# A transformer block with soft-routed experts: weights on two queues, other orders at the fill and at the couples' end

## The edit

The loads of Wv are issued by ScalarE's queue instead of SyncE's, ahead of the first power. TensorE does the third position rows, two fills (three before) and the first couple's turn ahead of b1's turns and of the wait for the projection weights. At the couples' end the dispatch turn of couple 5 goes between the two weighings, one small fill goes ahead of the last output projection, and the norm and logits of the last couple go ahead of the dispatch softmax of the couple before it; VectorE adds the attention of couple 6 before the last masks. ScalarE loads the Gelu table after the last slots. In the first expert group VectorE copies the ahead weights into slot 0 behind the two bias additions.

```diff
+        def load_projection(queue, n, w):
+            load_rows(queue, lambda j: w_a[:, j, n * D:(n + 1) * D], lambda q: w_b[q, n * D:(n + 1) * D], w, wqkv_loaded)
...
-            for n, w in enumerate((wq, wk, wv)):
-                load_rows(sp, lambda j: w_a[:, j, n * D:(n + 1) * D], lambda q: w_b[q, n * D:(n + 1) * D], w, wqkv_loaded)
+            load_projection(sp, 0, wq)
+            load_projection(sp, 1, wk)
...
+            pe.wait_ge(emb_used, 1)
+            position_rows(2)
+            keep_busy(3, 4 * P, 2)
+            turn_xa(0)
             pe.wait_ge(b1_loaded, 16)
             for t in range(KT2):
                 ins = turn(pe, psum[:, XB + 1, t * NE:(t + 1) * NE], b1_sb[0:NE, t:F:KT2], NE)
             ins.then_inc(b1_turned, 1)
             pe.wait_ge(wqkv_loaded, 16 * 12)
             pe.wait_ge(pad_ready, 1)
-
-            pe.wait_ge(emb_used, 1)
-            position_rows(2)
-            keep_busy(3, 4 * P, 3)
-            turn_xa(0)
...
             weigh(LAST, 0)
+            turn_dispatch(LAST - 2)
             weigh(LAST, 1)
             turn_y(LAST, 0)
             turn_y(LAST, 1)
-            turn_dispatch(LAST - 2)
             slots(LAST - 2)
             turn_yn(LAST)
+            keep_busy(3, 2 * P)
             project_out(LAST)
             turn_xn(LAST - 1)
             logits(LAST - 1)
-            keep_busy(3, 4 * P)
-            turn_dispatch(LAST - 1)
-            slots(LAST - 1)
+            keep_busy(3, 4 * P, 2)
             turn_xn(LAST)
             keep_busy(3, 2 * P)
             logits(LAST)
-            keep_busy(0, 4 * P, 2)
+            turn_dispatch(LAST - 1)
+            slots(LAST - 1)
             turn_dispatch(LAST)
             slots(LAST)
...
                 if r is not None:
-                    add_attention(r)
+                    if r != LAST - 1:
+                        add_attention(r)
...
             dispatch_norm(LAST - 2)
+            add_attention(LAST - 1)
             mask_scores(LAST, 2, 0)
             mask_scores(LAST, 2, 1)
             variances(None, None, LAST - 1)
...
             variances(None, None, LAST)
             dve.sem_inc(var_ready, 1)
-            dispatch_max(LAST - 1)
-            dispatch_norm(LAST - 1)
             finish_norms(NC, None, LAST)
             centre_router(LAST)
-            dispatch_max(LAST)
-            dispatch_norm(LAST)
+            for c in (LAST - 1, LAST):
+                dispatch_max(c)
+                dispatch_norm(c)
...
-                if g == 0:
-
-                    dve.wait_ge(ahead_loaded, 16)
-                    dve.tensor_copy(w1_slot(0), ahead).then_inc(w1_loaded[0], 16)
                 for part, (t0, t1) in enumerate(((0, 4), (4, KT2))):
...
                         ALU.add).then_inc(bias_added, 1)
+                if g == 0:
+
+                    dve.wait_ge(ahead_loaded, 16)
+                    dve.tensor_copy(w1_slot(0), ahead).then_inc(w1_loaded[0], 16)
...
             act.preload_act_table_set("natural_log_exp_and_others")
+
+            act.wait_ge(tok_landed[0][J - 1], 16)
+            load_projection(act, 2, wv)
             first_power(0)
...
             copy_pv(LAST, 0)
+            copy_dispatch(LAST - 2)
             copy_pv(LAST, 1)
-            copy_dispatch(LAST - 2)
             chain_power(LAST)
             copy_ynt(LAST)
             copy_slots(LAST - 2)
             copy_xnt(LAST - 1)
+            chain_power(NC)
             stash(LAST - 1)
-            chain_power(NC)
+            copy_xnt(LAST)
             dispatch_exp(LAST - 1)
+            stash(LAST)
             copy_dispatch(LAST - 1)
+            dispatch_exp(LAST)
+            copy_dispatch(LAST)
             copy_slots(LAST - 1)
-            copy_xnt(LAST)
-            stash(LAST)
-            dispatch_exp(LAST)
-
-            act.preload_act_table_set("gelu_and_others")
-            copy_dispatch(LAST)
...
+            act.preload_act_table_set("gelu_and_others")
             act.dma_start(b2_rows, b2).then_inc(b2_loaded, 16)
```

## The computation

```python
h = layernorm(tok_table[x] + pos_table[x] + type_table[mask]) * gamma + beta      # (16, 128, 192)
q, k, v = (layernorm(h) @ W for W in (Wq, Wk, Wv))                                # 12 heads of 16
s = tril(taylor_exp(q) @ taylor_exp(k).T)                                         # causal, chunk of 128
h = h + (s @ v / s.sum(-1)) @ Wo
z = layernorm(h)
logits = l2norm(z) @ (scale * l2norm(phi))                                        # (16, 128, 64)
d, c = softmax(logits, axis=tokens), softmax(logits, axis=experts)
xs = einsum('bmd,bmn->bnd', l2norm(z), d)                                         # one slot per expert
ys = gelu(xs @ w1 + b1) @ w2 + b2                                                 # 64 experts, 192 -> 768 -> 192
h = h + einsum('bnd,bmn->bmd', ys, c)
```

## Baseline

| | before |
|---|---|
| median of 3 runs | 306.98 us (305.42 to 307.10) |
| the profiled execution's own time | 304.31 us |
| its span in the trace | 302.6 us |
| TensorE matmul busy | 255.2 us, 84% |
| VectorE busy | 185.2 us, 61% |
| ScalarE busy | 98.4 us, 33% |
| GpSimd busy | 62.3 us, 21% |
| bytes moved by DMA | 82.26 MB, mean 272 GB/s |
| chain that ended last, by engine | DMA 47%, PE 38%, DVE 5%, ACT 5% |

### Its profile

How to read it: one execution, slowest core, us unless ns; L and a number is a source line. 1 busy time by engine, 2 the same in 40 slices (tenths; PEclk the granted TensorE clock), 3 DMA queues, 4 the chain that set the end, 5 groups by cost and what they waited for, 6 DMA issues and landing times.

```text
span 302.6 us, 6231 instructions
## 1 busy us (share of the span) xinstructions
PE 255.2 (84%) x2529; PEld 178.2 (59%) x2529; DVE 185.2 (61%) x491; ACT 98.4 (33%) x243; POOL 62.3 (21%) x78
## 2 busy tenths in 40 slices
PE   1929698999999999977879957998989891898865
PEld 1926375777778778654434537677565560376435
DVE  6765387887988877664141574686556460294435
ACT  1011546577675766733421450002020200110110
POOL 4753858477333000000100000000000000000000
PEclk9968879999999999989999995999999997799999
DMA  4579175837592000059359999999999999999926
GB/s 80 143 191 343 15 244 147 330 55 312 146 419 92 0 3 3 2 223 422 144 194 415 414 425 413 412 426 411 414 421 417 410 425 414 412 425 404 391 107 210
DMA packets 22141, 82.26 MB, mean 272 GB/s; under 512 B 2624, under 2 KB 8480, under 8 KB 18016
## 3 DMA queue, kind: packets, MB, share of 16 engines
q1 hardware_dynamic: 18704, 78.67, 65.9%
q0 software_dynamic: 2208, 2.56, 4.4%
q10 hardware_dynamic: 1200, 0.64, 0.8%
HBM read 80.09 MB, written 1.77 MB: 271 GB/s over the span
## 4 chain that ended last, share of the span: by engine, by line
DMA 47%; PE 38%; DVE 5%; ACT 5%; SPq 3%; issue 2%; POOL 1%; DVEq 0%; ACTq 0%
DMA ring<-in_L_ffn_w_dram 44%; PE psum L453 33%; PE psum L260 5%; ACT ring L1206 1%; DMA ring<-in_L_attn_Wv_dram 1%; DVE ring L798 1%; SPq L287 1%; DMA late<-in_L_tok_tok_table_dram,late 1%; SPq L288 1%; DMA ring<-in_mask_BS_i_dram 1%; ACT ring L1193 1%; SPq L319 1%; DVE late L803 1%; POOL late L392 1%; DVE ring L1114 0%
## 5 line engine op out<-in xcount | busy, mean ns | idle before, releaser
L453 PE MATMUL psum<-late 128*128 128x192 f32 (+4 forms) x576 | 84.1, 315 | 8.5 <-DVE late L1080 4.0
L453 PEld LDWEIGHTS psum<-late 128*128 128x128 f32 (+2 forms) x576 | 72.4, 190 | 19.3 <-issue 8.8
L453 PE MATMUL psum<-ring 128*32 128x128 f32 (+5 forms) x908 | 63.6, 326 | 7.3 <-ACT ring L1206 2.1
L453 PEld LDWEIGHTS psum<-ring 128*32 128x32 f32 (+3 forms) x908 | 43.6, 149 | 20.5 <-issue 7.5
L453 PE MATMUL psum<-ring,late 128*32 128x384 f32 (+2 forms) x428 | 43.5, 475 | 2.7 <-ACT late L1316 1.8
L1098 DVE TENSOR_TENSOR hidden<-hidden,psum 128x384 f32<-128x384 f32 x64 | 35.4, 553 | 10.6 <-PE psum L453 5.8
L453 PE MATMUL psum<-ring,group_slots 128*32 128x384 f32 x384 | 34.6, 511 | 6.6 <-DMA ring<-in_L_ffn_w_dram 6.6
L798 DVE SCALAR_TENSOR_TENSOR ring<-ring,late 128x512 f32<-128x512 f32 x48 | 31.1, 690 | 10.4 <-ACT ring L1206 9.4
L447 POOL COPY group_slots<-slots_t 64x192 f32<-64x192 f32 (+1 forms) x16 | 5.5, 343 | 134.1 <-PE psum L453 83.6
L453 PEld LDWEIGHTS psum<-ring,late 128*32 128x32 f32 (+1 forms) x428 | 20.5, 122 | 21.1 <-issue 21.1
L1206 ACT ACTIVATE ring<-psum 128x512 f32<-128x512 f32 x48 | 26.1, 595 | 10.5 <-PE psum L453 10.4
(11 more groups left out here) (116 smaller groups left out, 221.3 us busy)
## 6 DMA issues: line engine op xcount, KB each, us to landing
ring<-in_L_ffn_w_dram SPq DMA_DIRECT2D x59, 1152.0 KB, 11.2
ring<-in_L_ffn_w_dram SPq DMA_DIRECT2D x8, 576.0 KB, 6.2
out_dram<-hidden SPq DMA_DIRECT2D x8, 192.0 KB, 2.0
late<-in_L_ffn_w_dram SPq DMA_DIRECT2D x1, 1152.0 KB, 12.6
late<-in_L_tok_tok_table_dram,late POOLq DMA_INDIRECT x16, 3.2
ring<-in_L_tok_type_table_dram SPq DMA_DIRECT2D x1, 192.0 KB, 3.2
pos_type_table<-ring SPq DMA_DIRECT2D x1, 192.0 KB, 1.9
ring<-in_L_attn_Wq_dram SPq DMA_DIRECT2D x2, 96.0 KB
```

The lines of the kernel that those rows point to most:

```text
L453: return pe.matmul(to, of, by, start=start, stop=stop, skip_group_check=True)
```

## Measured

New time over old: 0.9685, so faster.

The changed kernel took 296.67 us (median of four runs, 295.94 to 297.55), beside 306.25 us for the kernel before in the same session (305.42 to 307.10): a ratio of 0.9685 with a 95% interval of 0.9657 to 0.9714, or 9.6 us off. Of the 3.0 us between forecast and median, 2.3 are gain beyond the forecast; the other 0.7 lies in the value before, which the forecast took at 306.98 us and a fourth run brought to 306.25.

What follows compares the result with a forecast made beforehand. From 156 us full DMA engines (410 GB/s) set the pace, so only an earlier first expert group helps: 4.7 + 1.5 + 0.4 + 0.7 = 7.3 us off 306.98 gives 299.7 us, 8 in 10 between 296.8 and 302.6.

Steps and rivals of the forecast that it cites:

- the reordering frees the fill: At the fill: position rows and two fills run before the weights' wait, so the first projection begins near 23.4, 5.2 us earlier.
- the fill is worth 4.7 us: At the fill: VectorE's next steps gain somewhat less than the first projection's 5.2 us, counted as 4.7 us.
- the couples' end is worth 2.6 us: At the end of the couples: three gains of 1.5, 0.4 and 0.7 us ahead of the first expert group.
- the norm ahead of the softmax: End of the couples: last centring, without the preceding couple's softmax before it, and final slots come about 1.5 us sooner.
- the table: End of the couples: the table load leaves the chain ahead of the first expert group, 0.4 us.
- the projection's clock: Last output projection, at a granted clock of 0.66 before: the fill put ahead of it may win back about 0.7 us.
- the later copy of the ahead weights is worth 0: First expert group: the later copy moves no bytes and should leave the queue fed, 0 us.
- the transfers set the pace behind the couples: From 156 to 291.0 us: DMA engines full at 410 GB/s, so only an earlier first expert group ends the kernel earlier.
- The rival: First couples: fewer fills leave TensorE half its clock, costing the reordering's gain and more, ending near 309 us; slower: 0.03.

## Review

### Why the prediction had the side right and the size too small

The main cause of the 9.6 us is TensorE's new order in the fill: position rows, two fills and the first turn run ahead of its wait for the projection weights. Put alone into the old kernel, the fill's part took 299.18 us beside 306.13, 6.95 us less. The rest of the change, without the fill's part, took 304.45 beside 306.46, 2.0 us less. Together that is 9.0 of the 9.6 us; the intervals of the two ratios (0.9735 to 0.9847 and 0.9901 to 0.9962, or 4.7 to 8.1 us and 1.2 to 3.0) cover the remainder.

**That the reordering frees the fill: right, and by its order rather than its queues.** The first projection had waited for weights, with 6.6 us of position rows, fills and turn still to do behind that wait. Ahead of it they fill time in which VectorE makes the input. With the loads of Wv put back on the first queue, the last weights were copied 1.7 us later, but the projection started only 0.3 us later and the kernel took 297.25 us. The new fill also has two fills on the identity for three; what that is worth wasn't tested apart (in the two traces of the old kernel one fill took 0.9 and 1.3 us, on the way to the projection).

**That the fill is worth 4.7 us: this is the step that failed, a term too small; it measured 6.95.** The mechanism held, and between the two traces first compared even the size did: the steady couples (those that run alike, behind the first ones) begin at 60.64 us instead of 65.44, 4.8 us earlier. But that size took the waits of one trace for the usual ones, and this was a quick execution, of 304.31 us where the usual one takes about 306.3. A second trace of the unchanged kernel, of 306.87 us, ran its fill at a mean granted clock of 0.64 instead of 0.75, began the projection at 29.30 instead of 28.59 and the steady couples at 66.41 instead of 65.44. Over three traces with the old fill the steady couples begin at 65.44, 66.41 and 66.96 us, mean 66.3; over four with the whole new fill at 60.64, 59.49, 61.18 and 59.37, mean 60.2. The difference is 6.1 us. The remaining 0.9 us up to 6.95 is placed by no trace; it lies within the interval.

Part of the scatter comes from ahead of the fill: the load of the mask, with which the chain begins, ended between 2.87 and 3.48 us. Counted from its end, the first projection began 25.1, 26.4 and 26.9 us later with the old fill (granted clock over the fill 0.75, 0.64 and 0.65), and 19.5 us later in all four traces with the whole new one (1.00, 0.78, 0.94 and 0.78). In the later two traces of the old fill the rows and fills behind the wait took 6.5 us instead of 5.5, at the lower clock, and the weights landed 0.2 and 0.8 us later. The new fill showed neither: TensorE ended its spare work before VectorE delivered, 1.71 us ahead at a clock of 1.00 and still 0.18 us at 0.78.

**That the couples' end is worth 2.6 us (1.5 for the norm ahead of the softmax, 0.4 for the table, 0.7 for the projection's clock): right in place, and right in net time by luck, by way of two errors that nearly cancel.** The first is that it gained more up to the final slots: from the last steady couple to those slots the old kernel took 31.5 us in the first trace and 31.9 in the second, the changed one 27.5. Of the 3.9 us to the first trace, 0.4 lie ahead of the last output projection, 1.4 in the projection (1.56 us instead of 2.93), 1.3 between it and the last couple's centring, VectorE's step that hands the normalised rows to TensorE (3.2 us behind it instead of 4.5), and 0.8 behind that, where the table load left the chain. The second error is that the forecast put at nothing what the next stage gives back: from the final slots to the end of the span the three traces with the old end took 154.7, 155.7 and 155.1 us, the five with the new end 156.4 to 157.0, some 1.5 us more. So the kernel with this part alone gained only 2.0 us. In its trace the final slots and the first expert group's w1 matmuls took 7.50 us instead of 5.93, at a granted clock that had been full until then; four of the five traces with the new end have such a stretch there, none of the three with the old end. It isn't the whole cause: the changed kernel's own trace has none there and still took 156.4 us.

**That a fill ahead of the output projection may win its clock back: the clock came back, but not through that fill.** Without the fill the six matmuls still took 1.56 us. The new end as a whole did it: they took 1.56 us in all five traces with it, with the old or the new fill, and 2.93, 2.46 and 2.93 in the three without. Which of its edits did isn't shown.

**That the later copy of the ahead weights is worth 0: not contradicted.** With the copy back in front the kernel took 296.84 us beside 296.67.

**That the transfers set the pace behind the couples: mostly right.** Same bytes, same rate (383 GB/s from the first expert group on, 386 before), and the fill's gain passed through to the end. But they don't set it alone. In the changed kernel's trace TensorE, at a clock of 0.60 from 248 to 255 us, takes the chain over from the transfers. And in the second trace of the old kernel two chain pieces on transfers took 14.57 and 8.91 us instead of 13.76 and 8.36, for a cause that isn't shown: a half-clock stretch of TensorE ends about where they begin in both traces.

**The rival, that fewer fills would cost the clock in the first couples and end near 309 us: it didn't come.** The stretch from the first projection to the steady couples had a mean clock of 0.91 before and after.

### What to carry to other kernels

Put work that needs only early inputs ahead of a wait for late ones, and check what the next engine then waits for: here the work put ahead of the wait was worth most of 7 us, and a second load queue moved the next step by 0.3 us. Before summing a forecast, set the profiled execution's own time beside the median: where it is 2 us quicker, as here, the stalls in its trace may be those of a good run, and a change that removes stalls may win more than they show. Count stages from the end of the first load, not from the span's start, when traces are compared: it took out most of the scatter of the new fill. A gain read at the end of a chain isn't yet won in time, since the next stage can give part of it back; here some 1.5 of 4 us.

### What the runs showed of the hardware

TensorE's half clock (0.50, the 1.2 GHz level) came in several stretches of every trace, mostly at the same stages; what differed from execution to execution was above all their length. In the two traces of the unchanged kernel they lay at about 18 to 25 and 16 to 27 us (the fill), 35 to 42 and 37 to 44 (the first couples), 134 to 137 and 136 to 143 (the couples' end), 182 to 189 and 183 to 190, and 253 to 260 and 255 to 262 (the expert groups). In the second of them the clock fell while TensorE stood idle for 3.41 us ahead of b1's turns (until 17.60 us), and was full again only behind the position rows and most of the fills, near 26.5 us. The last output projection of this kernel took 2.93 us in one trace and 2.46 in the other, by how much of it met the stretch.

A change of order moved the stretches: with the new end none came at the couples' end, but four of five traces had one in the first expert group, where the old end had none. The mean granted clock of the old kernel's timed runs beside the experiments lay between 0.933 and 0.955, that of the changed kernel between 0.954 and 0.971. It doesn't rank the runs of one kernel: the slowest of the changed kernel's four, 297.55 us, had 0.965, two quicker ones 0.954.

The Trainium skill says in "TensorE: Matmul & The Clock Gate", under "What's actually happening", that the number of matmuls which run at the low clock at the start of a kernel varies from run to run. The two traces of the unchanged kernel agree in kind, at a later place: their fills ran at 0.75 and 0.64.
